# Gate folded into the values, a two-step norm and a rearranged tail in an attention-and-experts kernel

**Profile.** One profiled execution on the slowest core, in us unless ns is written; L12 is line 12 of the kernel. 1 busy time (PEld: TensorE's weight loads), 2 busy tenths in 40 slices (PEclk: granted clock), 3 DMA queues, 4 the chain that ended last, 5 costly groups with the idle time before them and its releaser, 6 DMA issues.

```text
span 351.9 us, 8676 instructions
## 1 busy us (share of the span) xinstructions
PE 318.6 (91%) x2494; PEld 298.5 (85%) x2494; DVE 255.7 (73%) x924; ACT 195.9 (56%) x518; POOL 180.0 (51%) x192
## 2 busy tenths in 40 slices
PE   7899999999989899989997989879999999999940
PEld 6758899989978789889997978869999999999940
DVE  5988787996997968899868777624444447888743
ACT  2456653556433564354455656446766768887731
POOL 5023004132048665277743767777897775454540
PEclk9999999999999999999999999989999999999995
DMA  7489000000001001011230223363213258446514
GB/s 192 123 249 291 2 0 3 1 2 0 2 1 41 23 17 45 9 54 47 70 76 17 71 70 83 108 157 88 77 36 98 79 142 272 119 119 188 166 41 117
DMA packets 37279, 29.00 MB, mean 82 GB/s; under 512 B 8961, under 2 KB 32769, under 8 KB 37233
## 3 DMA queue, kind: packets, MB, share of 16 engines
q1 hardware_dynamic: 31856, 19.25, 20.7%
q0 software_dynamic: 4320, 8.92, 7.7%
q10 hardware_dynamic: 1056, 0.26, 0.3%
HBM read 16.41 MB, written 12.01 MB: 81 GB/s over the span
## 4 chain that ended last, share of the span: by engine, by line
PE 56%; DVE 27%; issue 4%; DMA 4%; SPq 3%; POOL 2%; DVEq 1%; ACT 1%; ACTq 0%; POOLq 0%
PE ps_t L1258 14%; PE ps_s L1241 14%; PE ps_o L1171 9%; PE ps_t L1185 4%; DVE nmax L935 3%; PE ps_s L1081 3%; PE ps_s L1083 2%; PE ps_s L1082 2%; PE ps_s L1228 2%; DVE h L722 2%; DVE h_f L775 1%; DVE h L732 1%; PE ps_m L1132 1%; DVE o_gated L814 1%; DVEq L374 1%
## 5 line engine op out<-in xcount | busy, mean ns | idle before, releaser
L672 ACT ACTIVATE probs<-ps_s,w_t 128x128 f32<-128x128 f32 x284 | 81.0, 368 | 40.9 <-issue 28.5
L567 POOL DMA_INDIRECT pairs<-pT,dst_i x71 | 69.2, 975 | 37.2 <-DVE pT L1020 24.8
L544 POOL DMA_INDIRECT slots<-h,slot_i x64 | 63.4, 991 | 31.7 <-issue 17.9
L1241 PE MATMUL ps_s<-xT,w_t 128*128 128x128 f32 x568 | 76.2, 278 | 2.8 <-DVE w_t L995 2.8
L1258 PE MATMUL ps_t<-w_sb,probs 128*128 x568 | 76.4, 278 | 0.5 <-ACT probs L672 0.5
L1241 PEld LDWEIGHTS ps_s<-xT,w_t 128*128 128x128 f32 x568 | 70.0, 194 | 3.3 <-issue 3.2
L1258 PEld LDWEIGHTS ps_t<-w_sb,probs 128*128 128x128 f32 x568 | 69.9, 194 | 1.0 <-issue 0.7
L1171 PE MATMUL ps_o<-v_sb,pT 128*128 128x128 f32 x512 | 62.6, 276 | 2.6 <-DVE o_gated L814 2.6
L1171 PEld LDWEIGHTS ps_o<-v_sb,pT 128*128 128x128 f32 x512 | 60.5, 192 | 5.0 <-DVE o_gated L814 3.9
L995 DVE COPY w_t<-w_sb 128x516 f32 x71 | 31.2, 439 | 37.4 <-issue 32.2
L639 ACT ACTIVATE probs<-ps_s,nmax 128x1024 f32<-128x1024 f32 x32 | 35.6, 1111 | 37.8 <-DVE nmax L935 37.7
(11 more groups left out here) (179 smaller groups left out, 420.1 us busy)
## 6 DMA issues: line engine op xcount, KB each, us to landing
xs<-slots SPq DMA_DIRECT2D x71, 65.0 KB
pT<-pairs SPq DMA_DIRECT2D x8, 512.0 KB, 4.4
w_sb<-in_L_ffn_w_dram SPq DMA_DIRECT2D x1, 2048.0 KB, 14.8
out_dram<-x_sb SPq DMA_DIRECT2D x8, 256.0 KB
x_sb<-in_L_attn_x_dram SPq DMA_DIRECT2D x3, 512.0 KB, 3.9
pairs<-pT,dst_i POOLq DMA_INDIRECT x71, 2.3
slots<-h,slot_i POOLq DMA_INDIRECT x64, 2.4
slots<-blank SPq DMA_DIRECT2D x1, 520.0 KB
```

What stands on the lines that cost most here:

```text
L544: nc.gpsimd.indirect_dma_start(out=slots_dram, out_offset=bass.IndirectOffsetOnAxis(ap=slot_i[:, k, first + t:first + t + 1], axis=0), in_ ...
L567: nc.gpsimd.indirect_dma_start(out=y_dram, out_offset=bass.IndirectOffsetOnAxis(ap=dst_i[:, u, 0:1], axis=0), in_=y_sb[:, u], in_offset=No ...
L672: ins = nc.scalar.activation(gT[:, t % 2, j * P:(j + 1) * P], ps_h(t)[:, j * P:(j + 1) * P], ACT.Gelu_apprx_tanh, bias=w1_t[:, t % 3, HID ...
L1241: ins = nc.tensor.matmul(ps_h(t)[:, j * P:(j + 1) * P], w1_t[:, t % 3, j * P:(j + 1) * P], xT[:, t % 3], start=True, stop=True)
```

**Old kernel.**

| | before |
|---|---|
| device time, median of 3 | 353.87 us (353.56 to 354.23) |
| profiled execution: time / span | 353.71 us / 351.9 us |
| TensorE matmul busy | 318.6 us (91%) |
| VectorE busy | 255.7 us (73%) |
| ScalarE busy | 195.9 us (56%) |
| GpSimd busy | 180.0 us (51%) |
| mean granted clock | 0.983 |
| chain that ended last | PE 56%, DVE 27%, issue 4%, DMA 4%, SPq 3% |

**Reference program.**

```python
mod = (_silu(L0_c) @ L0_wmod).reshape(B, 6, 1, -1)
sa, ca, ga, sb, cb, gb = (mod[:, k] for k in range(6))
ga = (2 * (ga >= 0) - 1) * jnp.maximum(jnp.abs(ga), 0.25)     # gb likewise
h = _layernorm(x) * (1 + ca) + sa
q, k, v = h @ Wq.T + bq, h @ Wk.T + bk, h @ Wv.T + bv
x = x + ga * (softmax(q @ k.T) @ v)
h = _layernorm(x) * (1 + cb) + sb
topk_w, topk_idx = top_k(softmax(h @ w_router), 2)
x = x + gb * sum_k(topk_w[k] * (gelu(h @ w1[e_k] + b1[e_k]) @ w2[e_k] + b2[e_k]))
```

**Patch.** From batch 1 on the first gate is multiplied into the value weights and the value bias (`wv_g`, `bv_g`, once a batch), so that the attention output needs only its softmax factor, and one instruction adds it to x. The late norms (groups 4 to 7) are two multiply-adds a block: (x - mean) * (1 + c) directly behind the block's statistics, then * rstd + s. In the tail the steps are laid out anew: one step more, the last norm one step sooner, units 4 and 5 routed in one step each, unit 5's scatters directly behind those of unit 4, the blank writes one tile sooner, and the second listing cut into `tile_steps` and `tile_codes`, in two steps. VectorE reads the number of the next expert behind each weight copy, not ahead of it. Three loads of pairs are issued later.

```diff
-TAIL = {NT + 2: (None, ("G", NG - 2, 1)), NT + 3: (("G", NG - 2, 2), None), NT + 4: (None, ("R", 4, 0)),
-        NT + 5: (("G", NG - 1, 1), None), NT + 6: (("G", NG - 1, 2), None), NT + 7: (("R", 5, 0), None),
-        NT + 9: (("T", 1, 0), None)}
-LAST_NORM = NT + 4
-STEPS = NT + 10
+TAIL = {NT + 3: (("G", NG - 2, 1), None), NT + 4: (("G", NG - 2, 2), None), NT + 5: (("G", NG - 1, 1), ("R", 4, 0)),
+        NT + 6: (("G", NG - 1, 2), None), NT + 7: (("R", 5, 0), None), NT + 10: (("T", 1, 0), None)}
+LAST_NORM = NT + 3
+STEPS = NT + 11
...
-SCATTER_LATE = {**{t: (3, 2) for t in range(1, 4)}, **{t: (4, 2) for t in range(5, 9)}, **{t: (5, 2) for t in range(10, 14)}}
-BLANKS = 11
-STEP_AFTER = {1: NT + 3, 3: NT + 4, 5: NT + 5, 7: NT + 6, 8: NT + 7, 10: NT + 8, 13: NT + 9}
-PAIRS_AT = {0: 43, 1: 43, 2: 43, 3: 43, 4: 52, 5: 56, 6: 62}
+SCATTER_LATE = {**{t: (3, 2) for t in range(1, 4)}, **{t: (4, 2) for t in range(4, 8)}, **{t: (5, 2) for t in range(8, 12)}}
+BLANKS = 10
+STEP_AFTER = {1: NT + 3, 3: NT + 4, 5: NT + 5, 6: NT + 6, 8: NT + 7, 9: NT + 8, 11: NT + 9, 13: NT + 10}
+PAIRS_AT = {0: 43, 1: 45, 2: 48, 3: 51, 4: 54, 5: 57, 6: 62}
...
+                for t in range(GQ):
+                    ins = nc.vector.scalar_tensor_tensor(h2[:, g * GQ + t, 0:D], h2[:, g * GQ + t, 0:D], rstd2[:, t:t + 1], mod_b[:, b, 1],
+                                                         ALU.mult, ALU.add)
+                ins.then_inc(s("h2_ready"), 1)
...
+                    if who >= 4:
+                        route(who, 1)
...
+                    if j < TPB:
+                        nc.vector.scalar_tensor_tensor(o_gated[:, t], ps_o[:, t * P:(t + 1) * P], rinv[:, j:j + 1], mod_b[:, 0, 0],
+                                                       ALU.mult, ALU.mult).then_inc(s("o_taken"), 1)
+                    else:
+                        nc.vector.scalar_tensor_tensor(x_sb[:, j], ps_o[:, t * P:(t + 1) * P], rinv[:, j:j + 1], x_sb[:, j],
+                                                       ALU.mult, ALU.add).then_inc(s("o_taken"), 1)
...
-                nc.vector.tensor_tensor(x_sb[:, j], x_sb[:, j], o_gated[:, t], ALU.add).then_inc(s("sum_made"), 1)
+                if j < TPB:
+                    nc.vector.tensor_tensor(x_sb[:, j], x_sb[:, j], o_gated[:, t], ALU.add).then_inc(s("sum_made"), 1)
...
+                if g >= POOL_GROUPS:
+                    ins = nc.vector.scalar_tensor_tensor(h2[:, j, 0:D], x_sb[:, j], mv2[:, g % 2, t, 0:1], mod_b[:, j // TPB, 2],
+                                                         ALU.subtract, ALU.mult)
...
+                if i % TPB == GATE_A_STEP + 1 and i // TPB + 1 < B:
+                    b = i // TPB + 1
+                    nc.vector.tensor_tensor(wv_g[:, 0], wvT, mod_b[:, b, 0], ALU.mult)
+                    nc.vector.tensor_tensor(bv_g[:, 0], bv_bc[:], mod_b[:, b, 0], ALU.mult).then_inc(s("wv_ready"), 1)
...
-                for u, at in {1: COUNTED[1] + 2, 2: COUNTED[2] + 3, 3: NT + 5, 4: NT + 6, 5: NT + 8}.items():
+                for u, at in {1: COUNTED[1] + 2, 2: COUNTED[2] + 3, 3: NT + 3, 4: NT + 6, 5: NT + 8}.items():
...
                 if i == NT + 8:
+                    tile_steps(LEVELS)
+                if i == NT + 9:
                     tile_codes(1, LEVELS)
...
-                e = expert[n] = load_expert(dve, n)
-                row = w1_sb[:].rearrange("p e h -> p (e h)")[:, bass.ds(e * (HID + HB), HID + HB)]
+                if n not in expert:
+                    expert[n] = load_expert(dve, n)
+                row = w1_sb[:].rearrange("p e h -> p (e h)")[:, bass.ds(expert[n] * (HID + HB), HID + HB)]
                 nc.vector.tensor_copy(w1_t[:, n % 3], row).then_inc(s("tile_weights"), 1)
+                if 2 <= n and n + 1 < ALL_TILES and n + 1 != FULL:
+                    expert[n + 1] = load_expert(dve, n + 1)
```

More of the change, by code:

```diff
@@ L275, in build @@
         o_gated = sb("o_gated", [P, GQ, D])
+        wv_g = sb("wv_g", [P, 1, D])
+        bv_g = sb("bv_g", [P, 1, D])
         h2 = sb("h2", [P, NT, ROW])
@@ L338, in build @@
             "m_filled m_freed h_hi_ready h_lo_ready qk_hi "
-            "scores max_ready exp_ready turned copied output_ready o_taken sum_made h2_ready "
+            "scores max_ready exp_ready turned copied output_ready o_taken sum_made wv_ready h2_ready "
             "choice_made weight_sub weight_exp route_slots route_blanks diag_ready route_tiles blank_ready "
@@ L729, in ln2_rows @@
                 b = g * GQ // TPB
[L730 to L733, removed]
                 if g < POOL_GROUPS:
+                    for t in range(GQ):
+                        ins = nc.vector.tensor_scalar(h2[:, g * GQ + t, 0:D], x_sb[:, g * GQ + t], mv2[:, g % 2, t, 0:1], rstd2[:, t:t + 1],
+                                                      ALU.subtract, ALU.mult)
                     ins.then_inc(s("z2_ready"), 1)
                     return
-                link(ins)
-                link(nc.vector.tensor_tensor(rows, rows, mod_b[:, b, 2:3].to_broadcast([P, GQ, D]), ALU.mult))
-                nc.vector.tensor_tensor(rows, rows, mod_b[:, b, 1:2].to_broadcast([P, GQ, D]), ALU.add).then_inc(s("h2_ready"), 1)
+                for t in range(GQ):
+                    ins = nc.vector.scalar_tensor_tensor(h2[:, g * GQ + t, 0:D], h2[:, g * GQ + t, 0:D], rstd2[:, t:t + 1], mod_b[:, b, 1],
+                                                         ALU.mult, ALU.add)
+                ins.then_inc(s("h2_ready"), 1)
             def clamp(g, sgn):
@@ L790, in round_of @@
                     nc.vector.tensor_tensor(v_sb[:, who % 2, a:a + GQ], bank_of(r).rearrange("p (a b) -> p a b", a=GQ),
-                                            bv_bc[:].rearrange("p (o d) -> p o d", o=1).to_broadcast([P, GQ, D]),
+                                            (bv_g[:, 0] if who else bv_bc[:]).rearrange("p (o d) -> p o d", o=1).to_broadcast([P, GQ, D]),
                                             ALU.add).then_inc(s("m_freed"), 1)
@@ L813, in take_output @@
                     t = j % GQ
-                    nc.vector.scalar_tensor_tensor(o_gated[:, t], ps_o[:, t * P:(t + 1) * P], rinv[:, j:j + 1], mod_b[:, j // TPB, 0],
-                                                   ALU.mult, ALU.mult).then_inc(s("o_taken"), 1)
+                    if j < TPB:
[4 more added lines that the diff above has]
+                                                       ALU.mult, ALU.add).then_inc(s("o_taken"), 1)
             def residual(j):
@@ L825, in residual @@
                     nc.vector.reciprocal(rinv[:, j + 2:j + 3], rsum[:, j + 2:j + 3])
-                dve.wait_ge(s("sum_made"), j + 1)
+                if j < TPB:
+                    dve.wait_ge(s("sum_made"), j + 1)
                 link(nc.vector.bn_stats(stats2[:, t], x_sb[:, j]))
@@ L830, in residual @@
                     dve.wait_ge(s("h2_ready"), g - 1)
-                ins = nc.vector.bn_aggr(mv2[:, g % 2, t], stats2[:, t])
+                link(nc.vector.bn_aggr(mv2[:, g % 2, t], stats2[:, t]))
                 if t == GQ - 1:
-                    link(ins)
                     nc.vector.tensor_scalar(var2[:], mv2[:, g % 2, :, 1], EPS, None, ALU.add).then_inc(s("var2_ready"), 1)
+                if g >= POOL_GROUPS:
+                    ins = nc.vector.scalar_tensor_tensor(h2[:, j, 0:D], x_sb[:, j], mv2[:, g % 2, t, 0:1], mod_b[:, j // TPB, 2],
+                                                         ALU.subtract, ALU.mult)
+                    if t == GQ - 1:
+                        link(ins)
             def choose(g):
@@ L893, in count_tiles, with tile_steps @@
                 link(nc.vector.tensor_scalar(upto_n[:, level + 1], count[:], BIG, None, ALU.add))
-            def tile_codes(stage, levels):
+            def tile_steps(levels):
                 J = levels * E
@@ L905, in tile_codes @@
                 link(nc.vector.tensor_tensor(dif, sh[:, 1:J], sh[:, 0:J - 1], ALU.subtract))
+            def tile_codes(stage, levels):
+                J = levels * E
+                end, dif = end_t[:, 0:1 + J], step[:, 0:J - 1]
                 me = iota_p[:, stage:stage + 1]
@@ L954, in attend @@
                     take_output(products_of(i))
-                for u, at in {**COUNTED, 4: NT + 3, 5: NT + 6}.items():
+                for u, at in COUNTED.items():
                     if i == at + 2:
@@ L970, in attend @@
                 if i == COUNTED[1] + 3:
+                    tile_steps(1)
                     tile_codes(0, 1)
                 if i == NT + 8:
+                    tile_steps(LEVELS)
+                if i == NT + 9:
                     tile_codes(1, LEVELS)
@@ L976, in attend @@
                         weights(k, 0)
-                    if i == (26, NT + 9, None)[k]:
+                    if i == (26, NT + 10, None)[k]:
                         weights(k, 1)
@@ L1130, in round_of @@
                 if kind == "P" and n >= 6:
+                    if who >= 1:
```

(3 more changed lines are left out.)

**Effect.** The edit saved 0.59% of the run time.

| | before | after |
|---|---|---|
| device time, median of 8 runs each | 354.24 us (353.56 to 355.85) | 351.96 us (350.99 to 353.45) |
| ratio | | 0.9941, 95% interval 0.9916 to 0.9965 |
| profiled execution: time / span | 353.71 / 351.9 us | 353.45 / 351.6 us |
| VectorE busy | 255.7 us | 251.3 us |
| TensorE matmul busy | 318.6 us | 320.7 us |

The kernel is 0.6% faster. The spans say less, 0.3 us: in the profiled execution of after, the first block's maximum (the first `nmax` instruction) begins at 19.81 us, in that of before at 18.46 us, ahead of everything that the change touches.

A forecast was written before the change was run, and what follows sets the result against it. VectorE and TensorE share the pace through the attention steps; in the tail, the load behind the blank writes sets the end. Sum: 353.87 - 1.8 - 0.5 + 0.6 = 352.2 us, range 350.2 to 354.4.

The forecast's parts named there:

- the attention steps: Attention steps, 60 to 180 us: folded gate takes some 5 us off VectorE; 1.8 us of TensorE's 5.6 idle credited.
- the late norms with the early reading of the expert number: Late norms spread over more steps, and shorter VectorE steps in the first expert tiles: 0.5 us credited for both.
- the blank writes: Tail: writes start one load earlier, about 1.3 us, but the load behind is needed about 1.9 us sooner; 0.6 us lost.
- the late norms save little work: Late norms: they save little work but spread it over more steps; part of the 0.5 us credit.
- the wait for the listing: Tail, at 221.35 us: splitting the listing shortens TensorE's 2.22 us wait, but the 2.50 us load wait takes that up.
- The closer scatters: Tail: directly following scatters end sooner, yet the blocked loads go first; nothing credited.
- The strongest way to the other side: Tail: routing packed before the tenth tile delays blank writes by 1.5 us or more; 355.0 us; chance of slower 0.24.

The follow-up runs named there:

- the tail alone: The changed kernel with fold and late norms undone (tail layout, cut listing, blank writes at tile 10, spaced pair loads, early expert number kept): 356.24 us, ratio 1.0038.

**Why the prediction came out, and which of its terms were off.**

The forecast was 352.2 us from 353.87 us, 0.5% less; the median is 351.96 us, the ratio 0.9941. It was a sum of three terms: 1.8 us less for the attention steps, 0.5 us less for the late norms with the early reading of the expert number, 0.6 us more for the blank writes; the rest was put at nothing. The first was near. But the norms gave more than was credited, the new tail cost more, and the pair loads weren't in the sum. That the total came within 0.3 us is in good part luck, as these errors went opposite ways.

**Main cause.** The kernel got faster because the folded gate and the two-step norm shorten VectorE's work ahead of the expert tiles, and with it the moment at which the destination rows of tiles 9 to 11 release SyncE's queue (the release): from the first block's maximum it came at 195.18 us in place of 197.82 us. With these two alone, and the tail as before, the kernel took 351.34 us, ratio 0.9898 (0.9865 to 0.9931); with everything but these two, 356.24 us, ratio 1.0038 (1.001 to 1.0066). The new tail by itself is no gain; of its parts, the spaced pair loads bring something. In the traces after is 1.13 us ahead of before at tile 23 and 2.05 us at tile 69. The 0.92 us between are not the release's: the kernel before loses 0.97 us there against its full pace of 1.895 us a tile, after 0.05 us, and the tail alone 0.16 us. So this part comes with the tail (the pair loads or the early reading of the expert number), and in the tail alone it is more than used up ahead of tile 23.

**The attention steps: forecast 1.8 us; near, the match in part luck.** The reasoning was that the fold takes some 5 us off VectorE but TensorE had only 5.6 us of idle time there. From the first block's maximum to the last, 1.81 us were saved (160.32 to 158.51 us). But two kernels with the same instructions up to there saved 1.37 and 1.53 us, and the fold alone saved 1.28 us and gave a ratio of 0.9934 (0.9902 to 0.9966). Of TensorE's idle time of 5.6 us only 1.5 us went away; 4.1 us stayed.

**The norms: forecast, with the early expert number, 0.5 us; too small.** The step "the late norms save little work" counted VectorE's busy time, where they do save little. But the norm of the seventh group stood between TensorE and its next matmul, which waited 1.92 us before, 1.24 us with the fold alone and 0.69 us with fold and norms: the whole norm took VectorE 2.56 us (187.47 to 190.03 us), its remaining half takes 1.14 us. Adding the norms to the fold brought the release 1.50 us further forward, the median from 353.27 to 351.34 us and the ratio from 0.9934 to 0.9898. The early reading of the expert number was not tried by itself.

**The waits of the tail.** That the wait for the listing would shrink and be taken up by the wait for a load was right: 2.22 us became 0.38 us, and 2.50 us became 6.78 us. The tile whose load stands behind the blank writes is taken up 16.6 us behind the release in after (211.75 less 195.18). The distance is not fixed: with the old tail it was 17.7 us before, 18.0 us with the fold, 18.4 us with fold and norms, so that of the 3.01 us by which the release came sooner 2.29 us were left at tile 20.

**Blank writes a tile sooner: forecast a loss of 0.6 us; right in sign by all three measures, the size open.** The reasoning was that the writes gain one load, 1.2 to 1.3 us, but that the load behind them is then that of tile 19, needed 1.9 us sooner. With the writes put back at tile 11 the kernel took 350.52 us: 1.4 us less by the medians, 2.7 us less by the ratios (0.9866 against 0.9941, with intervals that overlap a little) and 0.4 us less in the trace at tile 23. The wait was 1.1 us shorter, not 0.6 us, as the writes at tile 10 brought the landing forward by 0.8 us, counted from the release, and not by 1.3 us. The clock behind the wait, which the term left out, hid most of that in the trace: it cost 2.91 us there and 2.42 us in after, so the shorter wait did not have the smaller loss. Put at tile 9, ahead of the load that must wait for the release, the writes made the kernel 349.98 us, 2.0 us less than at tile 10 by the medians (ratio 0.9846). This shows that the queue, not scatters or listing, holds this part of the tail. The closer scatters, put at nothing, weren't tried by themselves; no wait for them shows at the 25th tile.

**The layout of the tail's steps: forecast nothing; a loss where VectorE is crowded.** The strongest way to the other side was that routing work packed ahead of tile 10 delays the blank writes. It is real: with the tail alone the release came 3.78 us later than before, and tiles 5 to 8, where the last norm and a unit's routing meet, took 11.83 us in place of 7.07. But 1.19 us of the 3.78 had come in the attention steps, where that kernel is the same and ran at a granted clock of 0.68 for 4 us, and part of the rest is a second stretch at 0.60 in tiles 6 and 7. In the full change the clock stayed at 1.00 there and these tiles took 8.58 us, with fold and norms and the old layout 6.52 us, and the release is 0.37 us later than with the old layout although tile 3 was 1.6 us sooner. This is the crowding free of the clock. The kernel with fold, norms and spaced pair loads but the rest of the tail as before took 349.45 us, ratio 0.9838 (0.9815 to 0.9861), against 0.9941 for the full change: the rest of the change, the early reading of the expert number with it, costs 1.0%.

**The pair loads: not in the sum; a term that was left out.** The change issues five of them later, the second to the sixth, not three as the description of the change has it. Four loads of 512 KB in a row hold up the tile loads behind them once TensorE comes early enough: with fold and norms alone TensorE waited 0.93 us at one tile load and lost 1.8 us from tile 51 to tile 58 against the same kernel with spaced loads. In the full change this gain is smaller, as the kernel before lost only 0.4 us from tile 51 to tile 58 (and 0.5 us more up to tile 69).

What stays open: how the 2.5 us (by the ratios 3.6 us) between the full change and the kernel with the old layout and spaced pair loads split among crowding, blank writes, early reading and clock. The blank writes' place has 0.4 to 2.7 us of it, by what is compared; the clock's part changes from execution to execution.

**What to carry to other kernels.**

Find the release that the next long wait hangs on, and count only what moves it: here VectorE's time up to the destination rows of tiles 9 to 11, not TensorE's progress. In a queue that issues in order, put long writes that are ready ahead of the entry that has to wait, not behind it. Large loads in a row are paid by the loads behind them, and a wait of TensorE can cost its clock as well, so compare more than one execution before a difference of a microsecond is given to the change.

**What the runs showed that was not expected.**

The clock falls at different waits in kernels whose instructions are the same up to there. The kernels with fold and norms, without and with spaced pair loads, differ only from tile 43 on. Both have a wait of 2.22 us, by TensorE's timeline:

```profile
218.24 1.74 PE L1260 MATMUL ps_s<-xT,w_t 128*128 128x128 f32 x8 [2.22 <-DVE w_t L1012]
231.54 0.33 PE L1247 MATMUL ps_s<-ident,xs 128*128 128x128 f32 x1 [1.67 <-DMA xs<-slots]
```

```profile
218.45 1.13 PE L1260 MATMUL ps_s<-xT,w_t 128*128 128x128 f32 x8 [2.22 <-DVE w_t L1012]
231.49 0.48 PE L1247 MATMUL ps_s<-ident,xs 128*128 128x128 f32 x1 [2.94 <-DMA xs<-slots]
```

The windows of the first, then of the second (clock behind the busy times of the five engines):

```profile
218.00:222.00 4.00, 3.76 (x20) 3.79 (x21) 2.06 (x9) 1.14 (x4) 3.09 (x4) 0.57 0.37 110
232.00:236.00 4.00, 4.00 (x38) 4.00 (x38) 1.46 (x6) 2.74 (x11) 2.87 (x3) 1.00 0.41 105
```

```profile
218.00:222.00 4.00, 3.55 (x31) 3.56 (x32) 3.25 (x13) 1.42 (x5) 2.90 (x4) 1.00 0.35 102
232.00:236.00 4.00, 4.00 (x27) 4.00 (x27) 0.41 (x2) 1.70 (x6) 3.01 (x4) 0.70 0.41 107
```

In the first the clock is low behind the early wait, and the wait for the load, which is shorter for it, hides that: 0.06 us of excess. In the second it stays at 1.00 there and falls at the load, where it costs 1.43 us. So single executions of such kernels can differ by over a microsecond at tile 23 for this reason alone. It happens in the attention steps as well: behind the same wait, of 0.94 and 0.97 us, the granted clock stayed at 1.00 in the kernel before and fell to 0.50 (from 156 to 158 us) in the one with the new tail alone, 1.2 us of time.

The start moves as well: in the eight profiled executions the first maximum begins at 18.33 to 18.59 us in five kernels and at 19.81 to 19.97 us in three, with nothing changed ahead of it. A comparison of two spans needs this taken off.
